# A norm guard of a scan: a table of inner products by TensorE, summed by VectorE, in place of squares by ScalarE and GpSimd

## What was changed

The samples of the state are multiplied with themselves by TensorE, after the third of the four transposing steps: a table of 103 x 103 inner products of one unit, its diagonal the squares summed over the channels. VectorE adds the table of each unit to a sum in SBUF and compares the whole sum with 399.9 after the 8 units of a batch. At the end one more matmul counts the partitions that hold an entry above the bound. Where TensorE transposes normalised rows, where VectorE keeps logits, where ScalarE copies the second half of the transposed rows, and where TensorE first waits for the shared weights, is also moved. The whole diff:

```diff
--- before.py
+++ after.py
@@ -496,12 +496,11 @@
             state = [sb(f"state{s}", [P, KD, T]) for s in range(STATES)]
             BUFS = 3
             b_all = [sb(f"b_all{s}", [P, T]) for s in range(BUFS)]
-            sq = [sb(f"state_sq{s}", [P, KD, NORMS]) for s in range(2)]
-            sq_one = [sb(f"sq_one{s}", [P, KD, NORMS]) for s in range(2)]
             ACCS = 3
             scaled = [sb(f"scaled{s}", [P, 2 * D]) for s in range(2)]
             y_acc = [sb(f"y_acc{s}", [P, TB, D]) for s in range(2)]
-            all_in = sb("all_in", [P, 1])
+            all_in, row_out = sb("all_in", [P, 1]), sb("row_out", [P, 1])
+            rows_checked, rows_counted = sem("rows_checked"), sem("rows_counted")
             sgate = sb("sgate", [P, KD, E])
             sbx = sb("sbx", [P, 2 * KS])
             stats = sb("stats2", [P, GT, 6])
@@ -535,15 +534,15 @@
             ON_DVE, ON_ACT = 3, 3
             BY_PE = len(STEPS)
 
-            norms_in_psum = bank[:, SHARED, 64:64 + NORMS]
+            gram_in_psum = bank[0:NORMS, SHARED, 64:64 + NORMS]
 
             tanh_made, decay_made, u_made = sem("z_tanh"), sem("decay_made"), sem("u_made")
             b_loaded = sems("b_loaded", BUFS)
-            scanned, turned, y_added, sq_made, sq_summed = (
-                sem("scanned"), sem("turned"), sem("y_added"), sem("sq_made"), sem("sq_summed"))
-            sq_taken = sem("sq_taken")
+            scanned, turned, y_added, gram_done = sem("scanned"), sem("turned"), sem("y_added"), sem("gram_done")
             y_scaled, y_pooled = sem("y_scaled"), sem("y_pooled")
-            norms_checked, bounds_clear, checked = sem("norms_checked"), sem("bounds_clear"), sem("checked")
+            gram_added, batch_checked, bounds_clear, checked = (
+                sem("gram_added"), sem("batch_checked"), sem("bounds_clear"), sem("checked"))
+            gram_sum = [sb(f"gram_sum{s}", [NORMS, NORMS]) for s in range(2)]
             acc_loaded, acc_stored = sems("acc_loaded", ACCS), sems("acc_stored", ACCS)
             dt_tanh, dt_made, g_made = sem("dt_tanh"), sem("dt_made"), sem("g_made")
             batch_loaded = sems("batch_loaded", 2)
@@ -608,18 +607,6 @@
                                                   bank[:, TURN + (BY_PE * j + ON_ACT) % 2, i * D:(i + 1) * D], ACT.Copy,
                                                   scale=c_tok[:, b * TB + t, n:n + 1])
                         last.then_inc(y_scaled, 1)
-
-                    def square(j):
-                        b, n = j // N, j % N
-                        act.wait_ge(scanned, 2 * (j + 1))
-                        if n == 0:
-                            wait(act, sq_summed, b - 1)
-                            onto = sq[b % 2]
-                        else:
-                            before_last = (j - 2) // N * (N - 1) + (j - 2) % N
-                            wait(act, sq_made, before_last)
-                            onto = sq_one[j % 2]
-                        act.activation(onto[:], state[j % STATES][:, :, 0:T:SEG], ACT.Square).then_inc(sq_taken, 1)
 
                     def keep_gate(q):
                         act.wait_ge(gate_done, q + 1)
@@ -657,11 +644,10 @@
                             keep_gate(q)
                         if j > 0:
                             scale_y(j - 1)
+                        for g in group_at(j, COPIED):
+                            copy_xnT(g, 1)
                         if j + 1 < UNITS:
                             exps(j + 1, 1)
-                        square(j)
-                        for g in group_at(j, COPIED):
-                            copy_xnT(g, 1)
                         if n == 3 and b + 1 < NB:
                             clamp_dt(b + 1)
                         if n == 4 and b + 1 < NB:
@@ -682,13 +668,6 @@
                         pool.wait_ge(dt_made, b + 1)
                         g_b = gT4[:, k, b % KEEP, :]
                         pool.tensor_tensor(g_b, g_b, dtT4[:, k, b % KEEP, :], ALU.mult).then_inc(g_made, 1)
-
-                    def add_square(j):
-                        b, n = j // N, j % N
-                        pool.wait_ge(sq_taken, j + 1)
-                        if n > 0:
-                            wait(pool, sq_made, b * (N - 1) + n - 1)
-                            pool.tensor_tensor(sq[b % 2][:], sq[b % 2][:], sq_one[j % 2][:], ALU.add).then_inc(sq_made, 1)
 
                     def rstds(g):
                         c = g % 2
@@ -729,14 +708,12 @@
                             here = slice(hf * TH, (hf + 1) * TH)
                             pool.wait_ge(b_loaded[j % BUFS], 16 * (j // BUFS + 1))
                             wait(pool, turned, BY_PE * (j - STATES) + (2 if hf == 0 else BY_PE))
-                            wait(pool, sq_taken, j - STATES + 1)
+                            wait(pool, gram_done, j - STATES + 1)
                             if n == 0 and hf == 0:
                                 pool.wait_ge(g_made, KD * (b + 1))
                             pool.tensor_tensor(
                                 state[j % STATES][:, :, here], gT4[:, :, b % KEEP, here],
                                 b_all[j % BUFS][:, here].unsqueeze(1).to_broadcast([P, KD, TH]), ALU.mult).then_inc(u_made, 1)
-                        if j > 1:
-                            add_square(j - 2)
                         if n in (6, 7) and b + 1 < NB:
                             times_dt(b + 1, n - 6)
                         if j > 2:
@@ -745,9 +722,7 @@
                             rstds(g)
                             normalise(g)
                     add_scaled(UNITS - 3)
-                    add_square(UNITS - 2)
                     add_scaled(UNITS - 2)
-                    add_square(UNITS - 1)
                     add_scaled(UNITS - 1)
 
                 @block.tensor
@@ -765,14 +740,14 @@
                                     state[j % STATES][:, k, t // GT * CH + t % GT:(t // GT + 1) * CH:GT], ident[:])
                         last.then_inc(turned, 1)
 
-                    def add_squares(b):
-                        pe.wait_ge(sq_made, (N - 1) * (b + 1))
-                        wait(pe, norms_checked, b)
-                        wait(pe, xnT_made, KD * min(EARLY, 2 * b))
-                        wait(pe, logits_kept, min(EARLY, 2 * b - 1))
+                    def gram(j):
+                        wait(pe, gram_added, j)
+                        wait(pe, xnT_made, KD * min(EARLY, (j - 1 - TURNED) // KS + 1))
+                        wait(pe, logits_kept, min(EARLY, (j - 2 - FIRST_SLOT) // KS + 1))
                         for k in range(KD):
-                            last = pe.matmul(norms_in_psum, ones[:], sq[b % 2][:, k, :], start=(k == 0), stop=(k == KD - 1))
-                        last.then_inc(sq_summed, 1)
+                            h = state[j % STATES][:, k, 0:T:SEG]
+                            last = pe.matmul(gram_in_psum, h, h, start=(k == 0), stop=(k == KD - 1))
+                        last.then_inc(gram_done, 1)
 
                     def fc1(q, h):
                         g, i = q // KS, q % KS
@@ -787,7 +762,7 @@
                         last.then_inc((gate_done, x_done)[h], 1)
 
                     def logits(g):
-                        wait(pe, norms_checked, (KS * g + FIRST_SLOT + 1) // N)
+                        wait(pe, gram_added, KS * g + FIRST_SLOT + 2)
                         for i in range(GT):
                             for k in range(KD):
                                 last = pe.matmul(bank[:, SHARED, i * (E + 1):i * (E + 1) + E], xnT[g % 2][:, k, i * P:(i + 1) * P],
@@ -798,30 +773,32 @@
                         pe.wait_ge(xn2_made, g + 1)
                         wait(pe, xnT_made, KD * g + k)
                         wait(pe, logits_kept, g)
-                        wait(pe, norms_checked, (KS * g + TURNED) // N)
+                        wait(pe, gram_added, KS * g + TURNED + 1)
                         for i in range(GT):
                             last = pe.transpose(bank[:, SHARED, i * P:(i + 1) * P], xn2[g % 2][:, i, k * P:(k + 1) * P], ident[:])
                         last.then_inc(xn2_turned, 1)
 
-                    pe.wait_ge(s_loaded, 48)
                     for j in range(UNITS):
                         turn(j, 0)
                         turn(j, 1)
-                        if j > 0 and j % N == 0:
-                            add_squares(j // N - 1)
                         for q in slot_at(j):
+                            if q == 0:
+                                pe.wait_ge(s_loaded, 48)
                             fc1(q, 0)
+                        turn(j, 2)
+                        gram(j)
+                        turn(j, 3)
                         for g in group_at(j, TURNED):
                             turn_xn2(g, 0)
-                        turn(j, 2)
-                        turn(j, 3)
-                        for g in group_at(j, TURNED):
-                            turn_xn2(g, 1)
```

(41 more changed lines are left out.)

## What the kernel has to compute

```python
def step(h, inp):
    t, x_t, dt_t, B_t, C_t = inp
    dA = jnp.exp(soft_clamp(dt_t[:, :, None] * A[None], -8.0, 8.0, 0.5))
    h = h * dA + (dt_t * x_t)[:, :, None] * B_t[:, None, :]
    hnorm = jnp.sqrt(jnp.sum(h.astype(jnp.float32) ** 2, axis=(1, 2), keepdims=True))
    scale = jnp.minimum(20.0 / (hnorm + 1e-08), 1.0).astype(h.dtype)
    h = jnp.where(t % 10 == 0, h * scale, h)
    y = jnp.einsum('bdn,bn->bd', h, C_t) + D_param * x_t
    return (h, y)
```

## Where the time went without the edit

| | before |
|---|---|
| median of 3 runs | 1667.57 us (1659.38 to 1671.02) |
| profiled execution | 1667.67 us, span 1665.9 us |
| TensorE busy | 1396.7 us (84%) |
| VectorE busy | 1117.4 us (67%) |
| ScalarE busy | 1021.9 us (61%) |
| GpSimd busy | 1043.1 us (63%) |

### Its profile

One profiled execution on the slowest core, in us unless ns is written; L12 is line 12 of the kernel. 1 busy time (PEld: TensorE's weight loads), 2 busy tenths in 40 slices (PEclk: granted clock), 3 DMA queues, 4 the chain that ended last, 5 costly groups with the idle time before them and its releaser, 6 DMA issues. The chain is left out here.

```text
span 1665.9 us, 25480 instructions
## 1 busy us (share of the span) xinstructions
PE 1396.7 (84%) x5868; PEld 900.6 (54%) x5868; DVE 1117.4 (67%) x2359; ACT 1021.9 (61%) x1908; POOL 1043.1 (63%) x925
## 2 busy tenths in 40 slices
PE   6883568888897889298689677999999999999995
PEld 3331445455464555166466664666666666666663
DVE  5663998898899898365746543446666666666665
ACT  6877878889899887268487662333333333333331
POOL 6886999999999998200300004666666666666662
PEclk9997559899999999599799888999999999999998
DMA  3754243764755543877668533244444444544554
GB/s 140 265 194 167 99 144 114 258 213 161 277 168 162 192 160 142 289 281 268 231 237 274 178 121 126 88 139 141 161 149 163 171 152 158 175 153 150 170 163 148
DMA packets 98877, 297.34 MB, mean 178 GB/s; under 512 B 18096, under 2 KB 19120, under 8 KB 98608
## 3 DMA queue, kind: packets, MB, share of 16 engines
q1 hardware_dynamic: 74512, 223.44, 38.8%
q0 software_dynamic: 19968, 54.55, 9.5%
q10 hardware_dynamic: 4256, 17.71, 2.9%
HBM read 183.98 MB, written 111.67 MB: 177 GB/s over the span
## 5 line engine op out<-in xcount | busy, mean ns | idle before, releaser
L2192 PE MATMUL bank<-arena_dt,xgT 128*128 x832 | 393.9, 596 | 0.1
L2157 POOL DMA_INDIRECT choice_out<-ye,ids x208 | 205.8, 989 | 163.4 <-DVE ye L2292 160.0
L844 DVE TENSOR_TENSOR_SCAN state<-bank,state 128x1024 f32<-128x1024 f32 x128 | 291.5, 2278 | 15.8 <-POOL state L735 14.5
L735 POOL TENSOR_TENSOR state<-arena_x,b_all 128x1024 f32<-128x1024 f32 x128 | 300.3, 2371 | 1.2 <-DVE arena_x L838 1.2
L2258 ACT ACTIVATE gluT<-bank 128x256 f32<-128x256 f32 x208 | 79.7, 383 | 321.8 <-PE bank L2201 321.8
L2278 DVE TENSOR_TENSOR hid<-bank,arena_x 128x512 f32<-128x512 f32 x208 | 143.8, 691 | 183.1 <-PE bank L2192 183.1
L785 PE MATMUL bank<-arena_x,arena_dt 128*128 128x512 f32 x416 | 211.9, 634 | 44.4 <-ACT arena_dt L627 23.3
L2148 POOL DMA_INDIRECT xg<-x_norm,tokens x208 | 202.3, 973 | 70.7 <-issue 60.9
L763 PE MATMUL bank<-ident,state 128*128 128x128 f32 x1024 | 172.2, 316 | 63.6 <-DVE y_acc L853 35.9
L763 PEld LDWEIGHTS bank<-ident,state 128*128 128x128 f32 x1024 | 153.4, 212 | 124.9 <-DVE state L844 61.8
L2209 PE MATMUL bank<-arena_x,gluT 128*128 x832 | 213.9, 380 | 0.0
(11 more groups left out here) (219 smaller groups left out, 2345.0 us busy)
## 6 DMA issues: line engine op xcount, KB each, us to landing
b_all<-bc_rows SPq DMA_DIRECT2D x64, 512.0 KB, 4.4
hid_rows<-arena_dt SPq DMA_DIRECT2D x52, 512.0 KB, 5.3
hidr<-hid_rows SPq DMA_DIRECT2D x48, 512.0 KB, 4.7
y_in<-choice_out SPq DMA_DIRECT2D x32, 768.0 KB, 4.9
xin_in<-in_x SPq DMA_DIRECT2D x16, 512.0 KB, 3.6
x_skip<-xin_in SPq DMA_DIRECT2D x16, 512.0 KB, 2.7
x_norm<-arena_x SPq DMA_DIRECT2D x16, 512.0 KB, 5.4
xm<-x_mid SPq DMA_DIRECT2D x16, 512.0 KB, 3.3
```

What stands on the lines that cost most here:

```text
L735: pool.tensor_tensor(state[j % STATES][:, :, here], gT4[:, :, b % KEEP, here], b_all[j % BUFS][:, here].unsqueeze(1).to_broadcast([P, KD, ...
L844: dve.tensor_tensor_scan(h, decay(k), h, 0.0, ALU.mult, ALU.add).then_inc(scanned, 1)
L2157: pool.indirect_dma_start(out=choice_out, out_offset=bass.IndirectOffsetOnAxis(ap=ids[:, j:j + 1], axis=0), in_=ye[c][:], in_offset=None). ...
L2192: last = pe.matmul(bank[:, 2 + s, :], xgT[s][:, k, :], w1[:, k, ds(e_no * (2 * F), 2 * F)], start=(k == 0), stop=(k == KD - 1))
```

## Measured

The kernel now needs 2.9% more time.

| | before | after |
|---|---|---|
| median | 1667.74 us (1659.38 to 1671.02, 4 runs) | 1713.51 us (1712.92 to 1718.3, 4 runs) |
| ratio | 1 | 1.0289, 95% interval 1.0247 to 1.0331 |
| span of the profiled execution | 1665.9 us | 1711.2 us |
| VectorE busy in the span | 1117.4 us | 1129.3 us |
| TensorE busy | 1396.7 us | 1450.4 us |

A forecast was written before the change was run, and what follows sets the result against it. The prediction took VectorE and GpSimd to share the limit in the scan stage, about 163 to 668 us. Its terms, +16 - 10 - 10 = -4 us, gave 1664 us, range 1649 to 1680.

The forecast's parts named there:

- The 64 new VectorE additions are 16 us, and they lie on the path.: Scan stage: 64 VectorE additions from PSUM, estimated at 0.25 us each, add 16 us to the path.
- About 10 of the 14.5 us of VectorE's waiting for GpSimd should go.: Scan stage: VectorE waited 14.5 us for GpSimd before scans; about 10 us of it should go.
- Perhaps 10 of VectorE's other 30 us of idle should go, since ScalarE is lighter.: Scan stage: 30 us idle, mostly waits for TensorE's transposes behind a late ScalarE copy; perhaps 10 us go with lighter ScalarE.
- later transposes: Scan stage: transposes coming later, named without a size of their own, costing time whole along with the 16 us of additions.
- TensorE has room, and the table's matmuls end during a VectorE step.: Scan stage: TensorE, busy 403.56 of 505 us, takes 64 matmul pairs for 8; they end during a VectorE step.
- The relief of GpSimd.: Scan stage: the change removes 56 additions of 0.63 us, 35 us, from GpSimd, which shares the limit with VectorE.
- Start and end.: Kernel's two ends: the late wait for expert weights saves 1 us, the new last count costs 1 us.
- The strongest way to the other side, 1685 us: Scan stage: GpSimd only follows VectorE, its relief frees nothing; 16 us plus later transposes come out whole, about 1685 us.

## Looking back

### Why the prediction was wrong

The prediction was no change, 1664 us within 1649 to 1680; the kernel took 1713.51 us, 2.9% longer. The main cause has two parts, and both lie in where TensorE turns the normalised rows. The new guard keeps its table in the PSUM bank (a part of the memory that TensorE writes to) in which these rows are turned, so their first half waits for VectorE to read the table; and their second half now stands behind a matmul of the shared layer. With VectorE's additions left out only in the 13 units in which rows are turned behind them (3.4 us of work), the time fell from 1713.51 to 1685.13 us. With TensorE's second half alone moved back and the guard untouched, it fell to 1694.15 us. With both, and seven of the eight end-of-batch comparisons left out as well (that combination had stretched them), it was 1662.61 us, where the kernel before took 1667.74 us.

- *The 64 new VectorE additions are 16 us, and they lie on the path.* The size was right: 56 of 258 ns and 8 copies of 256 ns, 16.5 us. That all of it lies on the path was not: with both causes gone, a kernel with 51 readings of a table took 1662.61 us and one with 8 took 1661.61 us, with intervals that overlap. VectorE had 46 us of idle time in the stage for them. They do show in the plain units, which have little idle time: 6.81 us before, 6.97 us after.
- *About 10 of the 14.5 us of VectorE's waiting for GpSimd should go.* 14.5 became 5.9 us. This holds, and it was worth little, as VectorE waited for something else instead.
- *Perhaps 10 of VectorE's other 30 us of idle should go, since ScalarE is lighter.* This step failed, and so did giving no size to the "later transposes", which the prediction names only on its way to the other side. VectorE's waits for TensorE before its additions of states, 32 us, became 72 us (49.4 and 22.4 in its two groups). ScalarE is busy 26 us less in the stage (the squares' rows came to 37 us, but instructions of one engine overlap in the trace) and waits 71.5 us at the copies of turned rows in place of 4.9. The diff showed the moved lines, and the forecast priced only the instructions that it added and removed. The order alone, with the squares kept, cost 18 us.
- *TensorE has room, and the table's matmuls end during a VectorE step.* True in the timeline: in one unit the table ends at 389.65 us, while VectorE works until 390.15 us. What was overlooked is what comes behind the table: the program lets the next writer of that bank start only when VectorE's reading has ended, which makes a chain TensorE, VectorE, TensorE, ScalarE, TensorE out of work that had been loose. TensorE waited 16.6 us for the readings, in 13 units; in seven of them 1.94 or 1.95 us each. There the granted clock behind the wait was 0.50 to 0.64, and four matmuls of the shared layer took 3.02 to 3.78 us; in the five units with a wait of 0.36 us or less it was 1.00, and they took 1.98 us. The seven units took 84.7 us together with the reading and 56.4 us without. How much of these 28 us is the wait and how much the lower clock was not tried apart. The Trainium skill, "PSUM — Partial Sum Buffer", section "PSUM bank collisions raise a hardware error", says that the hardware does not arbitrate when TensorE writes a bank that another engine is reading, and that the guard has to be by bank and group of 32 partitions (by bank alone is its simple version) and not by address. No run here shows such a collision; the waits of the program respect it.
- *The relief of GpSimd.* GpSimd lost its 35 us of additions and waits 52.2 us for the table before it may refill a state buffer, which the forecast did not have: the first half of the buffer is now held until the third transposing step and the table are through, where two steps and a square released it. With both causes gone this fell to 13.5 us, so most of it followed from the stall.
- *Start and end.* TensorE's first wait went from 24.7 to 23.6 us and VectorE waits 1.2 us for the last count. Both as forecast.
- *The strongest way to the other side, 1685 us: GpSimd's relief frees nothing, and the additions and later transposes come out whole.* The side was right, and most of the reason was not: the additions did not come out whole. Its half sentence on later transposes was the true one, with a size that was not worked out, and its sum ended 28 us short.

The two causes act in different units. In the profiled executions, leaving out the reading took the seven units with the long wait from 84.7 to 56.4 us together and left the five long units that follow the once-a-batch preparation of the step sizes at 65.3 us (65.6 before it); moving TensorE's second half back took those five to 50.9 us and left the seven at 82.4 us. One at a time the two gave 28 and 19 us. That their sum is near the loss of 46 us is partly chance: in the kernel with the second half moved back the comparisons took 11.1 us in place of 2.8 us, which hides some of its gain, and with both out and seven comparisons fewer the time is 51 us lower, not 47. That kernel reads 51 of 64 tables and compares once, so a whole guard without the two causes stays unmeasured, and so does a table in a bank of its own. How much of the order's share comes from the first half of the rows being turned later was not tried apart.

### What to carry to other kernels

Before pricing the instructions that a change adds, list those that it moves and ask who waits for each: here 43 additions, 11 us of new VectorE work, made a difference of 1.0 and 2.3 us in two pairs of kernels, less than the runs can tell, and a few moved transposes cost some 20 us. Look at the long stretches one by one and not by their mean: here two causes made different units long, and each was cured almost only by its own repair. A result that shares a PSUM bank with other work makes the bank's next writer wait for its reader; removing 13 such readings, 3.4 us of work, was worth 28 us here. And when two repairs together do worse than one, look for an instruction whose duration changed.

### What the runs showed of the hardware

**Two inputs in SBUF beside GpSimd.** VectorE's comparison of the summed table with the bound (103 x 103, fp32, both inputs in SBUF) took 0.256 us or up to 6.30 us, by what GpSimd was doing. In the kernel without most additions and with TensorE's second half moved back, 7 of 8 were stretched, one to 4.98 us and six to 6.3 us; one of them ran from 428.47 to 434.77 us and ended 0.12 us behind the last of a row of GpSimd's instructions. That kernel took 1692.05 us, and 1661.61 us with only the last comparison. The additions, with one input in PSUM and otherwise the same form, stayed between 0.242 and 0.282 us in all kernels, also where GpSimd was at work. In the changed kernel itself six of the eight comparisons found GpSimd idle, waiting for TensorE's table, and took 0.26 us, so the stall hid this cost. The Trainium skill, "SBUF — State Buffer", section "Who interferes with whom", says that a VectorE instruction with two SBUF inputs contends with a GpSimd instruction that reads SBUF, that the order of issue decides who blocks, and that one with at most one SBUF input, outside the modes with two ports, does not contend. The traces agree on one input against two, with the figures above. On who waits for how long they show more than one case: in the example VectorE was held through three of GpSimd's instructions (4.72 us for two, and 1.30 us) that began after it, while with the second half moved back alone six comparisons took 1.64 us each and ended 0.13 us behind the instruction that ran when they started. What decides between the two is not shown.

**The clock of TensorE.** In the changed kernel the same four matmuls of the shared layer took 1.98 us at a granted clock of 1.00 (its level of 2.4 GHz) and 3.78 us at 0.50 (1.2 GHz), the second where TensorE had waited 1.94 us for VectorE shortly before. Not every such wait was followed by the lower clock: with the second half of the rows moved back, one wait of 1.94 us was followed by four matmuls in 1.96 us at 1.00.
